# Lists of 256 as four quarters of 64, new list lengths, and a stream each for fours and singles

## The diff under test

A tile of 256-slot lists now gathers 64 whole rows into each lane: the four lanes of a node each hold a quarter of its list with all 64 channels. Each lane sorts its quarter completely, TensorE and ScalarE move the quarters so that a lane holds 16 channels of all four, and the last stages of the network merge them. The list lengths are others, and the lengths 13 and 9 are rounded up to whole fours and have no singles. Fours and singles have buffers and semaphores of their own; both are started at the outset, and all fours still run before all singles. GpSimd asks for the next unit's keys before a unit's gathers, where it did so behind the unit's store.

```diff
-FLOW = ((48, 1), (128, 1), (256, 4), (64, 1), (40, 1), (32, 1), (24, 1), (20, 1), (16, 1), (12, 1), (10, 1), (8, 1))
+FLOW = ((128, 1), (256, 4), (60, 1), (36, 1), (28, 1), (23, 1), (20, 1), (17, 1), (13, 1), (11, 1), (9, 1))
 RARE = ((512, 8), (1024, 8))
 LEVELS = FLOW + RARE
 TOGETHER = 4
-QUADS = slice(7, 12)
+QUADS = slice(7, 11)
+FILLED = (13, 9)
...
-def sort_plan(low, cap):
-    needed = set()
+def sort_plan(low, cap, needed=()):
+    needed = set(needed)
+    if needed:
+        low = cap
...
+        in_group = sb("in_group", [P, FLOW_GROUPS], F32)
+        LANES = P // FLOW_GROUPS
+        shift_lanes = sb("shift_lanes", [P, FLOW_GROUPS, 2 * P - LANES], F32)
...
+                done(*[v.tensor_scalar(in_group[:, g:g + 1], group_f[FLOW_GROUPS][:], float(g), None, ALU.is_equal)
+                       for g in range(FLOW_GROUPS)])
+                done(*[v.tensor_scalar(shift_lanes[:, g, :], diff_wide[:], float(P - LANES - g * LANES),
+                                       in_group[:, g:g + 1], ALU.is_equal, ALU.mult) for g in range(FLOW_GROUPS)])
...
-                done(v.tensor_scalar(total[:, flow], total[:, flow], 1.0, None, ALU.max),
-                     v.tensor_copy(part[:], order_i[:]),
+                last, narrow = len(FLOW) - 1, [g for _, g in FLOW].index(FLOW_GROUPS)
+                done(v.tensor_copy(part[:], order_i[:]),
+                     *[v.tensor_scalar(quads_i[:, i:i + 1], total[:, QUADS.start + i:QUADS.start + i + 1],
+                                       float((TOGETHER - 1) * (cap in FILLED)), None, ALU.add)
+                       for i, (cap, _) in enumerate(FLOW[QUADS])],
                      v.tensor_scalar(slot_at[:], slot_at[:], 1.0, None, ALU.add))
-                done(v.tensor_scalar(quads_i[:], total[:, QUADS], -1.0, None, ALU.add),
+                done(v.tensor_scalar(quads_i[:], quads_i[:], TOGETHER.bit_length() - 1, None, ALU.logical_shift_right))
+                done(v.tensor_scalar(four[:, QUADS], quads_i[:], float(TOGETHER), None, ALU.mult),
                      v.tensor_tensor(slot_at[:], slot_at[:], at_level[:], ALU.mult))
-                done(v.tensor_scalar(quads_i[:], quads_i[:], TOGETHER.bit_length() - 1, None, ALU.logical_shift_right))
-                done(v.tensor_scalar(four[:, QUADS], quads_i[:], float(TOGETHER), float(TOGETHER), ALU.mult, ALU.max))
-                done(v.tensor_tensor(total[:, QUADS], total[:, QUADS], four[:, QUADS], ALU.subtract),
+                done(v.tensor_tensor(four[:], four[:], least_four[:], ALU.max))
...
+        def first_half(cap):
+            return 2 * ((cap + 3) // 4)
...
+                self.nbr = [csb(f"nbr_{self.name}{h}", [P, together * self.half], I32) for h in "ab"]
+                self.gathering = [csb(f"gathering_{self.name}{h}", [P, min(together * self.half * C, FLOW_FLOATS // 2)],
+                                      F32) for h in "ab"]
+                self.keys = csb(f"keys_{self.name}", [P, together, ROW], F16)
+                self.ids = csb(f"ids_{self.name}", [P, together], I32)
...
+        quads = Stream("q", TOGETHER, tuple(range(QUADS.start, QUADS.stop)), Q_CAP, AT_QUADS,
+                       NODES // P // TOGETHER + NQ).place()
+        singles = Stream("s", 1, tuple(i for i, (cap, _) in enumerate(FLOW) if cap not in FILLED), MAX_FLOW, 0, MOST_TILES).place()
+        STREAMS = (quads, singles)
...
                 def join(_):
+                    get(pe, part_sorted)
+                    of_parts = slots[0][:, 0:PART * C].rearrange("p (k c) -> p k c", c=C)
+                    some = 512 // width
+                    for q in range(groups):
+                        get(pe, turned_free[q % 2])
+                        for first in range(0, PART, some):
+                            for g in range(groups):
+                                at = P - LANES - g * LANES
+                                mm = nc.tensor.matmul(
+                                    turned_ps[q % 2][:, first * width:(first + some) * width].rearrange(
+                                        "p (k c) -> p k c", c=width),
+                                    shift_lanes[:, q, at:at + P], of_parts[:, first:first + some, bass.ts(g, width)],
+                                    start=(g == 0), stop=(g == groups - 1))
+                        mm.then_inc(turned_out, 1)
                     get(pe, narrow_ready)
                     for g in range(groups):
                         mm = nc.tensor.matmul(join_ps[:, bass.ts(g, width)], ident[:, bass.ts(g, P // groups)],
                                               narrow_agg[:], start=True, stop=True)
...
+                    act.sem_inc(st.weights_ready, 1)
+                    if st is singles:
+                        with act.If(u >= narrow_from):
+                            with act.If(u < narrow_to):
+                                move_parts()
+                                act.nop()
+                            with act.Else():
+                                act.nop()
+                            act.nop()
+                        with act.Else():
+                            act.nop()
+                        act.nop()
+                narrow_from, narrow_to = (act.value_load(tiles_of[0:1, k:k + 1], min_val=0, max_val=MOST_TILES)
+                                          for k in range(AT_NARROW, AT_FIRST))
...
+                def move_parts():
+                    n = PART * C // FLOW_GROUPS
+                    for q in range(FLOW_GROUPS):
+                        act.wait_ge(turned_out, q + 1)
...
+                        nc.scalar.copy(slots[1][:, q * n:(q + 1) * n], turned_ps[q % 2][:]).then_inc(act_step, 1)
...
+                        act.sem_inc(turned_free[q % 2], 1)
+                    act.sem_clear(turned_out)
+                    act.sem_inc(part_moved, 1)
...
-                for together, levels in PIPELINES:
-                    load_keys(together)
-                    load_keys(together)
-                    for level in levels:
-                        cap, groups = FLOW[level]
-                        width, half = C // groups, first_half(cap)
-                        rows_of = x1_rows.rearrange("n (g c) -> (n g) c", g=groups)
-                        def unit(_, cap=cap, width=width, half=half, rows_of=rows_of):
-                            get(pool, go_a)
-                            begin(gathered_a, begun_a)
-                            gather_rows(gather_half[0], nbr_half[0], half, together, width, rows_of, gathered_a)
-                            get(pool, go_b)
-                            begin(gathered_b, begun_b)
-                            gather_rows(gather_half[1], nbr_half[1], cap - half, together, width, rows_of, gathered_b)
-                            store_agg(together)
-                            load_keys(together)
-                        for_tiles(pool, most_units(together, level), count_units(pool, together, level), unit, False)
-                    store_agg(together)
+                def unit(st, level):
+                    cap = FLOW[level][0] // FLOW[level][1]
+                    half = first_half(cap)
+                    get(pool, st.go_a)
+                    load_keys(st)
+                    begin(st.gathered_a, st.begun_a)
+                    gather_rows(st, 0, half, st.gathered_a)
+                    get(pool, st.go_b)
+                    begin(st.gathered_b, st.begun_b)
+                    gather_rows(st, 1, cap - half, st.gathered_b)
+                    store_agg(st)
...
+                for st in STREAMS:
+                    load_keys(st)
+                for st in STREAMS:
+                    for level in st.levels:
+                        for_tiles(pool, st.most_of(level), st.count(pool, level), lambda _: unit(st, level), False)
+                for st in STREAMS:
+                    store_agg(st)
...
-                def find_neighbours(level, together):
+                def find_neighbours(st, level):
                     cap, groups = FLOW[level]
-                    get(dve, keys_ready)
-                    for j in range(together):
-                        emit_find(v, done, keys[:, j, 0:N], found, -(-cap // 8))
-                        pad_row = keys[:, j, N:ROW].bitcast(F32)[:, PAD_ROW:PAD_ROW + 1]
+                    for j in range(st.together):
+                        emit_find(v, done, st.keys[:, j, 0:N], found, -(-cap // 8))
+                        pad_row = st.keys[:, j, N:ROW].bitcast(F32)[:, PAD_ROW:PAD_ROW + 1]
                         if groups > 1:
-                            done(v.tensor_scalar(group_row[:], pad_row, float(groups), group_f[groups][:, 0:1],
-                                                 ALU.mult, ALU.add))
-                            pad_row = group_row[:, 0:1]
-                        done(v.tensor_scalar(nbr_next[:, j * cap:(j + 1) * cap], found[:, 0:cap], float(-groups),
-                                             pad_row, ALU.mult, ALU.add))
```

(190 more changed lines are left out.)

212 lines of the change are left out of this document (78 added, 134 removed).

## The computation

```python
m = nb.sum(-1)                                   # neighbours of a node
skip = where(m > 10, (m + 1) // 2, 1)            # drop every skip-th one, in both directions
adj_d = where(rem, 0.0, adj_)
vals = where(adj_d > 0, x[:, None, :, :], big)   # (B, N, N, C)
sv = sort(vals, axis=2)                          # each channel by itself
for tau, wt in zip([0.25, 0.5, 0.75], [0.25, 0.5, 0.25]):
    pos = tau * (m_valid - 1)                    # interpolated between floor(pos) and ceil(pos)
    agg += wt * quantile(sv, pos)
h = relu((x + agg) @ W1 + b1)
x = layernorm(x + h @ W2 + b2)
```

## The kernel as it stood

| what | value |
| --- | --- |
| time, median of three | 3510.7 us (3508.54 to 3514.04) |
| profiled execution | 3512.89 us |
| its span | 3510.7 us |
| VectorE busy | 2547.3 us (73%) |
| GpSimd busy | 1832.8 us (52%) |
| TensorE busy | 665.9 us (19%) |
| ScalarE busy | 546.7 us (16%) |
| indirect gathers of rows | 732 + 706 |

### Its profile

One profiled execution on the slowest core, in us unless ns is written; L12 is line 12 of the kernel. 1 busy time (PEld: TensorE's weight loads), 2 busy tenths in 40 slices (PEclk: granted clock), 3 DMA queues, 4 the chain that ended last, 5 costly groups with the idle time before them and its releaser, 6 DMA issues. The chain is left out here.

```text
span 3510.7 us, 16833 instructions
## 1 busy us (share of the span) xinstructions
PE 665.9 (19%) x2587; PEld 313.4 (9%) x2604; DVE 2547.3 (73%) x3992; ACT 546.7 (16%) x1096; POOL 1832.8 (52%) x1623
## 2 busy tenths in 40 slices
PE   5777777753000000000000000000000000000008
PEld 2333333311000000000000000000000000000005
DVE  5777777777448567686537798992099989898845
ACT  3455555522000000001010000000000000000111
POOL 0000000000577777777775778887782656676641
PEclk9888888877555555555555555555555555555555
DMA  2222222010111111111111110000010011111113
GB/s 104 81 81 81 81 81 81 33 31 13 29 33 32 25 33 33 35 43 35 45 36 34 25 26 13 4 5 7 10 20 7 15 18 22 27 27 25 32 33 66
DMA packets 122909, 128.20 MB, mean 37 GB/s; under 512 B 76566, under 2 KB 80976, under 8 KB 122834
## 3 DMA queue, kind: packets, MB, share of 16 engines
q0 software_dynamic: 54704, 64.07, 9.1%
q1 hardware_dynamic: 68130, 63.46, 5.6%
HBM read 104.01 MB, written 23.73 MB: 36 GB/s over the span
## 5 line engine op out<-in xcount | busy, mean ns | idle before, releaser
L1190 POOL DMA_INDIRECT gathering_a<-x_rows,nbr_a x732 | 901.1, 1231 | 256.4 <-issue 250.0
L981 DVE TENSOR_TENSOR slots<-slots 128x1024 f32<-128x1024 f32 (+13 forms) x1222 | 967.8, 847 | 17.4
L1190 POOL DMA_INDIRECT gathering_b<-x_rows,nbr_b x706 | 717.0, 1016 | 218.0 <-issue 207.7
L513 PE MATMUL wide_ps<-slots,z 128*64 128x512 f32 x768 | 378.7, 645 | 110.5 <-DVEq L609 95.1
L499 POOL TENSOR_TENSOR rstd<-var,power 128x8 f32<-128x8 f32 x8 | 13.1, 1637 | 691.7 <-DVEq L712 691.7
L1088 PE MATMUL join_ps<-narrow_agg,ident 128*32 128x16 f32 x8 | 0.6, 216 | 1829.8 <-DVEq L1302 1829.8
L942 DVE MAX8 found<-keys 128x8 f32<-128x1024 f16 x198 | 243.1, 1228 | 118.5 <-remote 87.8
L1253 DVE COPY nbr_b<-nbr_next 128x16 int32<-128x16 int32 (+11 forms) x33 | 6.2, 187 | 435.4 <-DMA gathering_b<-x_rows,nbr_b 431.9
L1126 ACT COPY flow_record<-record_next 128x8 f32<-128x8 f32 (+1 forms) x33 | 6.8, 205 | 1799.3 <-DVEq L1308 1786.0
L1171 POOL DMA_INDIRECT keys<-key_rows,flow_ids x79 | 94.3, 1193 | 248.5 <-issue 158.5
L986 DVE COPY slots<-slots 128x512 f32<-128x512 f32 (+14 forms) x516 | 199.3, 427 | 0.0
(11 more groups left out here) (203 smaller groups left out, 1747.1 us busy)
## 6 DMA issues: line engine op xcount, KB each, us to landing
slots<-in_adj SPq DMA_DIRECT2D x8, 4096.0 KB, 12.9
key_rows<-key_out SPq DMA_DIRECT2D x8, 2048.0 KB, 7.0
gathering_a<-x_rows,nbr_a POOLq DMA_INDIRECT x732, 2.6
gathering_b<-x_rows,nbr_b POOLq DMA_INDIRECT x706, 2.5
x_sb<-in_x SPq DMA_DIRECT2D x8, 256.0 KB, 3.4
xT_sb<-in_xT SPq DMA_DIRECT2D x8, 256.0 KB, 3.8
x_rows<-x_sb SPq DMA_DIRECT2D x8, 256.0 KB, 2.6
slots<-x_rows SPq DMA_DIRECT2D x8, 256.0 KB, 5.1
```

The source lines that it names most:

```text
L513: mm = nc.tensor.matmul(wide_ps[0:C, bass.ts(g, 512)], z[:, j, :], adjT_sb[:, j, bass.ts(g, 512)], start=(j == 0), stop=(j == T - 1))
L981: ops += [v.tensor_tensor(*three, op) for three in zip(*(pieces(ap, window) for ap in (view(dst, window, to), view(src, window, -src_from) ...
L1190: pool.indirect_dma_start(buf[:, (k * together + j) * width:(k * together + j + 1) * width], None, rows_of, bass.IndirectOffsetOnAxis(ap=n ...
```

## Forecast, written ahead of the run

The list stage was taken to hold the end: GpSimd's gather issue bounds the fours, VectorE the singles except around the 256-slot tile. The sum 3511 - 80 - 40 - 25 - 100 gave about 3265 us, range 3140 to 3400.

## Timing with the edit

New time over old: 0.9385, so faster.

The changed kernel takes 3296.9 us in the median of four runs (3289.75 to 3298.72), the kernel before 3511.9 us (3508.54 to 3514.04) beside it: a ratio of 0.9385, with a 95% interval of 0.9368 to 0.9401, 215 us less. The profiled execution of the changed kernel was its fastest, 3289.75 us with a span of 3287.7 us.

What follows compares the result with a forecast made beforehand.

Steps and rivals of the forecast that it cites:

- the tile of 256: In the singles, 64 gathers for 256 remove VectorE's 144 us wait; less the turn and copies, net minus 80 us.
- the lists: New list lengths cut 21 singles to about 17 and some padded gathers: minus 100 us; the fours' time stays near 980.
- the early start: The first single's gathers run while the last four is sorted: minus 25 us, little, since that list has 128 slots.
- the keys: Keys asked for before a unit's gathers save half of VectorE's 87.8 us of waits in 29 places: minus 40 us.
- the turn: In the 256-slot tile, TensorE matmuls take 41 us at 645 ns a record, nearer 60 at 0.50 clock, VectorE waiting.
- the slower side: Lengths 17, 9, 36 add merge levels, rounding adds two 80 us fours: 200 added against 145 saved, about 3565 us; chance 0.06.

## Looking back

### Why the prediction was right, and where it was not

Forecast were 3265 us, within 3140 to 3400; measured 3296.9. The direction, the range and the main cause hold. Of the four terms of the sum two had about the right size (80 for the tile of 256 and 100 for the lists, measured 112 and 84), one was nothing, and one, the early start, was too small and hung on what else was changed. That the sum came within 32 us is in part luck, since its errors ran both ways: the keys were 40 us too much, the tile 32 too little, and the early start too little as well.

**The main cause is the tile of 256-slot lists.** With 64 whole rows gathered into each lane for 256 parts of rows, VectorE's stop of 143.9 us for GpSimd's gathers became a stop of 31.2 us for the turn by TensorE. With the 256 gathers put back alone the kernel took 3408.8 us, 112 above the changed one and half of the 215 us gained; VectorE then stood still 144.0 us again. The forecast was 80, with 60 us for the turn at the clock that TensorE had all through the lists. The trace of the changed kernel has the turn like this (start, us, engine; then windows, with the granted clock third from the end):

```profile
2395.68 29.56 PE L1142 MATMUL turned_ps<-slots,shift_lanes 128*128 128x512 f32 x64 [1533.53 <-remote]
...
2426.59 7.03 DVE L1003 TENSOR_TENSOR slots<-slots 128x1024 f32<-128x1024 f32 x6 [31.24 <-ACTq L1224]
```

```profile
2395.60:2399.60 4.00, 3.92 (x5) 1.76 (x6) 0.00 (x0) 0.00 (x0) 3.09 (x4) 0.53 0.13 30
2399.60:2425.20 25.60, 25.60 (x60) 11.03 (x58) 0.00 (x0) 3.04 (x3) 5.02 (x6) 1.00 0.03 9
```

TensorE had done nothing for 1533 us and began at 1.2 GHz (0.53 granted in the first 4 us), but ran the rest at 2.4 GHz (1.00). So the 64 matmul records took 29.6 us: in the trace the first ones at 1.2 GHz begin 0.85 us apart, the later ones 0.43. At 0.85 throughout, the 64 would have taken some 55 us, by this estimate near the forecast. The forecast had not counted on the clock's rise. Its first figure, 41 us for 64 records of 645 ns, was also misread: 645 ns is how long one record lasts, and records overlap; the row it was read from, the convolution's matmuls in the kernel before, has 378.7 us busy for 768 of them, 0.49 us each and 32 us for 64. The Trainium skill, "TensorE: Matmul & The Clock Gate", section "What's actually happening", says that the array runs at 1.2 GHz when idle and at 2.4 GHz once it is kept busy; the trace agrees.

**The new lists** were put at 100 us, for some four singles fewer (17 for 21) and some padded gathers. With the old lengths put back alone the kernel took 3380.7 us: 84. Half of it came from singles: 15 for 18, 42 us. The other half came from the fours, which the forecast had left unchanged: at 13 units either way the new lengths need 36 gathers fewer, 43 us in a part that GpSimd bounds at 1.32 us a gather. The fears of the slower side didn't come true. Lengths of 17, 13, 11 and 9 cost the fours nothing, since VectorE has time to spare there, and against the kernel before there is one unit more, 13 for 12, and not two. That unit came with the plan's rounding and not with the lengths: with the old lengths the changed plan also has 13 fours, and 18 singles for 21. With the old lists and the whole gathers both put back, the fours end 79 us later than in the kernel before, and the singles behind the tile of 256 are 50 us shorter: 29 us net that no term of the forecast held.

**The early start of the singles** was put at 25 us, "little", because the first list now has 128 slots and its gathers outlast the last four. This was the wrong way round: a long first list has more to gain. With the singles started only behind the fours the kernel took 3377.6 us: 81. Of these, 74 lie ahead of the end of the list of 128. The early start takes away not only part of the wait for the gathers (71.1 to 49.8 us) but also the keys and the search for that list, some 51 us that now lie in the first gap of the fours. Another 10 us came where none was expected: the last stage's first transfer began 23.9 us after the last unit in the kernel before and 24.7 with the late start, but 13.3 to 15.1 wherever the start was early; why, no run shows. By the traces, how much the start gives goes with the order. With the old lists, a list of 48 in front, and the whole gathers, the streams and all else that remained of the change were worth 18 us; in that trace the list of 48, where the early start acts, took 38 us less and the gap 11, and the plan's rounding took 29 back. So the terms from single removals, 112, 84 and 81, are not added up; in the order of streams, quarters and lists they are 18, 112 and 84, which make the 214 us between the changed kernel and the kernel before as it ran beside these runs.

**The keys** were put at 40 us, half of the 87.8 us that VectorE waited ahead of its searches. This step failed. It read a wait at the place where keys are needed as a wait for the keys. In the changed kernel (timeline; POOL is GpSimd asking for the keys of the list of 60, DVE the unit before it and the search in these keys):

```profile
2043.84 2.00 POOL L1251 DMA_INDIRECT keys_s<-key_rows,ids_s  x1 [0.30 <-issue]
...
2276.34 0.15 DVE L1387 CAST out_ids_s<-record_s 128x1 int32<-128x1 f32 x1
...
2283.03 1.23 DVE L964 MAX8 found<-keys_s 128x8 f32<-128x1024 f16 x1 [6.54 <-remote]
```

These keys had been asked for 239 us earlier, and a key row lands 3.6 us after its issue in the median, yet VectorE stood still 6.5 us between the two units. With the keys asked for behind the store, as before, the kernel took 3298.4 us, and the waits were 95.7 us for 95.6. So it isn't the keys. What remains is VectorE's own way from one unit to the next, with its counts, loops and branches; that this is the whole of it was argued, not measured.

The sum, then: 80 became 112, 40 became nothing, and 25 and 100 became 102 (18 and 84), in the order in which they add up. The last stage behind its first transfer, which the change doesn't touch, took 82.4 to 91.1 us by TensorE's clock in that profile, and is no part of it.

### What to carry to other kernels

Where one engine issues a transfer for each slot, count the transfers and not the bytes: whole rows into four lanes and a turn of 31 us on idle engines did the work of 192 issues. With VectorE standing still, GpSimd started a gather every 1.25 us, whether a row had 16 channels or 64. When a long unit opens a new stage, start its search and transfers in the first gap of the stage before, and choose the order of the units for that. A wait is put down to what the waiter had asked for only after the trace shows that this came late: here the data had been in for over 200 us, and moving the request changed nothing.

### What was not expected of the hardware

A gather issued by GpSimd can take twice as long while VectorE works on two inputs. GpSimd's timeline in the changed kernel, around 2043.7 us, where VectorE begins to sort the list of 128 after standing still:

```profile
2040.02 0.94 POOL L1271 DMA_INDIRECT gathering_sb<-x_rows,nbr_sb  x1 [0.30 <-issue]
2041.27 0.94 POOL L1271 DMA_INDIRECT gathering_sb<-x_rows,nbr_sb  x1 [0.30 <-issue]
...
2053.17 1.97 POOL L1271 DMA_INDIRECT gathering_sa<-x_rows,nbr_sa  x1 [0.30 <-issue]
2055.44 1.97 POOL L1271 DMA_INDIRECT gathering_sa<-x_rows,nbr_sa  x1 [0.30 <-issue]
```

0.94 us become 1.97 us for many of them, and 39 DMAs started in 50 us become 27. It isn't VectorE's being busy as such: while it searches for neighbours, with instructions that read one large input, GpSimd's gathers stay at 0.94 us, 41 in 50 us. Windows of a search and of the sort (of the five busy times VectorE's is the third, GpSimd's the fifth):

```profile
1900.00:1950.00 50.00, 0.00 (x0) 0.00 (x0) 43.18 (x52) 0.00 (x0) 37.81 (x41) 0.50 0.12 27
...
2050.00:2100.00 50.00, 0.00 (x0) 0.00 (x0) 49.79 (x45) 0.00 (x0) 42.07 (x27) 0.50 0.08 18
```

This is one reason why the sort of a list of 128 hides only about half of the 256 gathers. The Trainium skill, "GPSIMD Engine Reference", section "Specifications", says that GpSimd shares its interfaces to SBUF with VectorE and contends with instructions of two SBUF inputs; the trace agrees, and gives the price of it for an issue of an indirect DMA.
